# One stored copy of each part of Q, with the rows of the two stacks in the order (part, feature, part)

### Which function is being tuned?

```
x = _ln(src) * (1.0 + scale) + shift
q = (x @ Wq + bq).reshape(B, S, N_HEAD, HEAD_DIM).transpose(0, 2, 1, 3)
k = (x @ Wk + bk).reshape(B, S, N_HEAD, HEAD_DIM).transpose(0, 2, 1, 3)
...
scores = jnp.einsum('bhqd,bhkd->bhqk', q / math.sqrt(HEAD_DIM), k)
scores = scores + attention_bias
scores = jnp.where(src_mask, -jnp.inf, scores.astype(jnp.float32))
probs = jax.nn.softmax(scores, axis=-1).astype(v.dtype)
```

### What was edited?

Q's parts are stored once in place of three times. The load of the Q stack reads every stored row three times in succession, with the 24 rows (part, feature) as the outermost dimension of its source. So the 72 rows of the Q stack come in the order (part of Q, feature, repeat) where they were (part of Q, repeat, feature). The rows of K follow: the scratch of K is laid out as (feature, part, head), its stores write eight separated pieces, and its loads read 24 rows as before, in the order (feature, part of K).

```diff
@@ -300,8 +300,8 @@
         ring = ctx.enter_context(nc.psum_tensor("ring", [P, RING, S], F32))
         ctx_acc = ctx.enter_context(nc.psum_tensor("ctx_acc", [P, S], F32))
 
-        scratch_q = [nc.dram_tensor(f"scratch_q{b}", (2, PARTS, PARTS, P, S), BF16, kind="Internal").ap() for b in range(B)]
-        scratch_k = [nc.dram_tensor(f"scratch_k{b}", (2, PARTS, P, S), BF16, kind="Internal").ap() for b in range(B)]
+        scratch_q = [nc.dram_tensor(f"scratch_q{b}", (2, PARTS, P, S), BF16, kind="Internal").ap() for b in range(B)]
+        scratch_k = [nc.dram_tensor(f"scratch_k{b}", (2, HD, PARTS, H, S), BF16, kind="Internal").ap() for b in range(B)]
 
         def bank_of(item):
             return ring[:, RING_PLACE[item] % RING, :]
@@ -402,10 +402,9 @@
                             sp.wait_ge(last_part_ready, 2 * k + s + 1)
 
                         if s == 0:
-                            sp.dma_start(scratch_q[b][l, p].rearrange("j r n -> r j n"),
-                                         qk_parts[:, p, 0:1, :].to_broadcast([P, PARTS, S])).then_inc(parts_out, 16)
+                            sp.dma_start(scratch_q[b][l, p], qk_parts[:, p, 0, :]).then_inc(parts_out, 16)
                         else:
-                            sp.dma_start(scratch_k[b][l, p], qk_parts[:, p, 1, :]).then_inc(parts_out, 16)
+                            sp.dma_start(scratch_k[b][l, :, p], qk_parts[:, p, 1, :]).then_inc(parts_out, 16)
 
             def load_stacks(step):
 
@@ -413,9 +412,10 @@
                 b = i // IB
                 h0 = (i % IB) * G
                 heads = slice(i * G, (i + 1) * G)
-                src = scratch_q[b][l].rearrange("i j (d h) n -> (i j d) h n", h=H)
-                sp.dma_start(q_stack[0:KP, heads, :], src[:, h0:h0 + G, :]).then_inc(stacks_in[i], 16)
-                src = scratch_k[b][l].rearrange("j (d h) n -> (j d) h n", h=H)
+
+                src = scratch_q[b][l].rearrange("i (d h) n -> (i d) h n", h=H)[:, h0:h0 + G, :].unsqueeze(1)
+                sp.dma_start(q_stack[0:KP, heads, :], src.to_broadcast([PARTS * HD, PARTS, G, S])).then_inc(stacks_in[i], 16)
+                src = scratch_k[b][l].rearrange("d j h n -> (d j) h n")
                 for p in range(PARTS):
                     rows = slice(p * PARTS * HD, (p + 1) * PARTS * HD)
                     sp.dma_start(k_stack[rows, heads, :], src[:, h0:h0 + G, :]).then_inc(stacks_in[i], 16)
```

### What does the profiler show before the change?

The page is one execution under the profiler, slowest core; times in us unless marked ns, Lnnn a source line. Parts: engine busy times, 40 slices in busy tenths (PEclk is TensorE's granted clock), DMA queues, the critical chain, the costliest instruction groups (busy, mean ns, idle before and its releaser), DMA issues.

```text
span 400.7 us, 6706 instructions
## 1 busy us (share of the span) xinstructions
PE 355.0 (89%) x2202; PEld 209.4 (52%) x2202; DVE 288.4 (72%) x1022; ACT 229.6 (57%) x396; POOL 150.0 (37%) x156
## 2 busy tenths in 40 slices
PE   4725689999999999999889999998999999999566
PEld 2314266565656655566546446665566545556132
DVE  2551799879798687599757774999888687895132
ACT  3410265867768653956737457767677664768201
POOL 2205245545454342264434322625546333452010
PEclk9985689999999999999999999999999999999959
DMA  5889999999999840366999631788999654700000
GB/s 164 324 268 240 222 292 303 288 303 336 381 379 308 303 186 1 119 226 235 317 270 244 247 105 62 267 311 280 276 300 334 255 204 164 279 7 0 0 0 28
DMA packets 27571, 88.39 MB, mean 221 GB/s; under 512 B 5064, under 2 KB 15886, under 8 KB 19344
## 3 DMA queue, kind: packets, MB, share of 16 engines
q10 hardware_dynamic: 8936, 61.08, 44.2%
q1 hardware_dynamic: 18600, 26.86, 23.1%
HBM read 81.04 MB, written 6.82 MB: 219 GB/s over the span
## 4 chain that ended last, share of the span: by engine, by line
PE 73%; issue 12%; DVE 6%; DMA 4%; ACT 2%; POOL 1%; SPq 0%; POOLq 0%; ACTq 0%; DVEq 0%
PE ring L843 25%; PE ctx_acc L854 13%; PE score L833 13%; PE ring L745 4%; PE ring L796 3%; PE ring L715 2%; PE ring L701 2%; PE ring L695 2%; DMA k_stack<-scratch_k 2%; PE ring L807 2%; PE ring L753 2%; PE ring L708 1%; PE ring L744 1%; DMA scratch_k<-work 1%; PE ring L862 1%
## 5 line engine op out<-in xcount | busy, mean ns | idle before, releaser
L539 POOL TENSOR_TENSOR bias<-row_max,bias 128x512 f32<-128x512 f32 x128 | 132.3, 1049 | 173.9 <-DVE row_max L1153 173.3
L1153 DVE CUSTOM_DVE_ANT_0 bias<-score,bias 128x512 f32<-128x512 f32 x256 | 166.4, 685 | 20.2 <-issue 18.6
L631 ACT ACTIVATE probs<-ring 128x512 f32<-128x512 f32 x256 | 135.2, 602 | 56.9 <-PE ring L843 54.3
L843 PEld LDWEIGHTS ring<-const,bias 128*128 128x128 f32 x1024 | 114.7, 143 | 35.7 <-issue 25.7
L843 PE MATMUL ring<-const,bias 128*128 128x128 f32 x1024 | 129.2, 276 | 4.2 <-ACT bias L623 3.7
L833 PE MATMUL score<-k_stack,q_stack 73*128 73x512 bf16 x256 | 79.1, 388 | 7.9 <-DVE row_max L1153 7.0
L854 PE MATMUL ctx_acc<-probs,v 128*9 128x512 f32 x512 | 65.6, 594 | 0.0
L623 ACT ACTIVATE bias<-bias,row_max 128x512 f32<-128x512 f32 x64 | 46.0, 721 | 28.0 <-DVE row_max L1153 27.9
L833 PEld LDWEIGHTS score<-k_stack,q_stack 73*128 73x128 bf16 x256 | 28.0, 115 | 51.4 <-DVE row_max L1153 42.9
L1160 DVE TENSOR_SCALAR bias<-bias,row_max 128x512 f32<-128x512 f32 x64 | 46.1, 720 | 0.9
L496 POOL TENSOR_TENSOR rstd<-rstd,minus_half 128x4 f32<-128x4 f32 x10 | 10.3, 1028 | 48.6 <-DVE rstd L961 48.5
(11 more groups left out here) (106 smaller groups left out, 243.3 us busy)
## 6 DMA issues: line engine op xcount, KB each, us to landing
bias<-in_bias_dram ACTq DMA_DIRECT2D x58, 1024.0 KB, 7.7
bias<-in_bias_dram SPq DMA_DIRECT2D x6, 1024.0 KB, 10.1
scratch_q<-work SPq DMA_DIRECT2D x12, 384.0 KB, 3.9
q_stack<-scratch_q SPq DMA_DIRECT2D x16, 288.0 KB
k_stack<-scratch_k SPq DMA_DIRECT2D x48, 96.0 KB
scratch_k<-work SPq DMA_DIRECT2D x12, 128.0 KB, 4.1
w<-in_L_cond_W_dram SPq DMA_DIRECT2D x4, 256.0 KB, 31.5
x<-in_x_t_dram SPq DMA_DIRECT2D x2, 256.0 KB, 2.9
```

The costliest lines, as they stand in the source:

```text
L539: nc.gpsimd.tensor_tensor(tile, top.to_broadcast([P, S]), tile, ALU.subtract).then_inc(shift_pool, 1)
L631: nc.scalar.activation(probs_of(step, j, c), bank_of(("turn", n)), ACT.Exp, scale=-1.0).then_inc(probs_ready, 1)
L843: mm = nc.tensor.transpose(bank[:, t * P:(t + 1) * P], bias[:, head % BIAS_HEADS, t, c * P:(c + 1) * P], ident)
L1153: nc.vector.tensor_tensor_reduce(bias[:, slot, t, :], score[:, m % BANKS, :], bias[:, slot, t, :], 1.0, LOWEST, ALU.add, ALU.max, row_max[ ...
```

### What were the times without the change?

| what | value |
|---|---|
| median of three runs | 408.74 us (404.99 to 410.85) |
| time of the profiled execution | 402.47 us |
| its span | 400.7 us |
| PE busy | 355.0 us (89%) |
| DVE busy | 288.4 us (72%) |
| ACT busy | 229.6 us (57%) |
| DMA traffic | 88.39 MB, mean 221 GB/s |
| HBM written | 6.82 MB |
| DMA packets | 27571 |

### Faster or slower?

Run time went up by 1.1%.

The changed kernel takes 411.35 us (median of 20 runs, 405.72 to 415.36), the kernel before 407.67 us beside it (20 runs, 403.0 to 411.07). The ratio is 1.0107, with a 95% interval of 1.0073 to 1.014: slower by about 1.1%. The ratio leaves out the executions over 1.5% slower than the fastest of the same kernel, so it is not the quotient of the two medians, which is 1.009. The profiled execution took 409.71 us with a span of 407.9 us, where that of before took 402.47 us with 400.7 us.

The account below looks back on a forecast made before the run. The prediction took the kernel as bound by TensorE and VectorE in a fixed, interleaved order. It summed 408.7 - 0.9 (earlier landing) - 0.3 (less contention at the start) = 407.5 us, range 403 to 411.5 us.

Parts of the forecast that it names:

- Only at the turn to the second layer: Second layer's start: the only place on the path, where the last K store takes 4.42 us and the K load 7.21 us.
- The last store lands 1 to 1.5 us earlier.: Turn to second layer: with a third of the Q traffic queued ahead, the last K store lands in about 3 us.
- The loads should cost what they cost now.: Stack loads: 16 Q loads still write 288 KB each and K loads keep 24 rows of 4 KB, so cost is unchanged.
- The earlier landing can give back 0.9 us and no more.: Second layer's first scores: TensorE has other work until 203.55 us and idled only 0.91 us, so the gain stops at 0.9 us.
- The rival: Step 8: pieced K stores or repeating load use fewer DMA engines; scores 5.8 us later, about 414.5 us; chance 0.05.

### Why was the prediction wrong?

The prediction was 407.5 us, slightly faster; the kernel became slower, 411.35 us for 407.67 us. **The main cause is the form of the K stores.** To follow the new order of Q's rows, each 128 KB store of a part of K writes eight separated pieces and not one whole. With K's scratch, stores and loads put back as they were, and Q left as changed, the kernel takes 400.87 us (ratio 0.9888, 0.9834 to 0.9943). With that store alone again in eight pieces, by padding, and the loads in their old order, it takes 412.21 us. The pieces cost about 11 us, and the half of the change that concerns Q gives back about 7.

Step by step:

- *"Only at the turn to the second layer" does the change lie on the path.* Right in the main. The last scores of the first layer start 2.07 us earlier than before in the profiled execution, the first scores of the second start 3.71 us later, four scores on it is 5.93 us, and the rest of the attention keeps that distance. From the first scores of the program to the turn the lead also fell, from 3.37 to 2.07 us, and the cause of that is open.
- *"The last store lands 1 to 1.5 us earlier."* This step failed. Counted from its issue it landed 1.76 us later, after 6.18 us instead of 4.42. The estimate priced the K stores by their bytes, which did not change, and took a shorter queue of Q ahead of them for the whole effect. For the Q half that is true, and more: with K whole, the last store lands in 1.80 us. But the pieced store has a price of its own. With little else in flight, it takes 2.7 us for 1.7.
- *Why this one microsecond becomes four beside the bias.* A bias transfer of 1 MB is issued a few tenths of a us after the last K store. With one stored copy of Q, the whole store gets through ahead of it: issued 0.49 us before the transfer, it landed in 1.80 us; in the last block, issued 0.21 us before one, in 1.88 us. In eight pieces, issued 0.24 us and 0.26 us before one, it took 6.22 and 6.88 us. Being whole is not enough where three copies of Q stand ahead in the queue: with the stores of before, and only the Q load changed, the whole K store issued 0.18 us before a bias transfer took 6.5 us. With the four bias transfers of that stretch cut to 128 KB each, the changed kernel's last store took 3.85 us and the kernel 402.61 us. The loads of the stack, issued once the store has landed, took longer as well: the stack landed 12.6 us after the issue of its Q load, for 8.7 before, and 9.7 us with the bias cut. That is the larger part of the delay.
- *The number of DMA engines.* The changed kernel makes 96 fewer packets under 512 B (5064 to 4968), 8 for each of the 12 K stores, and the semaphore of the stores ends a whole one in 16 steps and a pieced one in 8. By the Trainium skill, DMA: Bandwidth & Descriptors, section "Why a DMA increments its semaphore by 16 and not by 1", each DMA engine that takes part ends with one write to the semaphore, and a DMA runs on the largest number of engines, at most 16, that divides the slowest dimension of both patterns. By that rule a store of 8 by 16 rows runs on 8 engines, and the 96 missing packets agree. Sixteen pieces in place of eight, with the loads reading the same rows, brought the packets back to 5064 and the time to 404.77 us, for 412.21 us. The 4 us that remain above the whole store's 400.87 us belong to the pieces as such. SyncE spends 0.59 us to issue a store in sixteen pieces, 0.67 us in eight and 0.33 us on a whole one; whether this longer issue, beside a bias transfer issued at nearly the same time, is part of the cost was not tried by itself.
- *"The loads should cost what they cost now."* Right for their form, wrong for the changed kernel. The load that repeats rows holds SyncE's queue 0.8 us for 0.36, but with all stores as before it gave 407.22 us (ratio 0.9979, 0.9925 to 1.0034). In the changed kernel the K load that the scores await took 10.79 us for 7.21. With the same Q load and K put back as it was, the stack landed 8.0 us after the issue of its Q load; with the K store in eight pieces and the K loads in their old order, 12.9 us.
- *"The earlier landing can give back 0.9 us and no more."* The size was wrong. The limit came from TensorE's idle time in one profiled execution of the kernel before, 402.47 us long, quicker than any of its 20 timed runs (403.0 us at the least). The profiled execution with K put back is near the limit: of a lead of 2.53 us after the turn, 1.59 us were there before it, so 0.94 us came from it. The medians differ by more, 407.57 to 400.87 us. An ordinary execution seems to wait longer there. The spread points the same way: 404.24 to 412.52 us in 13 runs of before, 399.89 to 402.08 us in 4 runs of the kernel with K put back, whose profile shows no wait for a stack at this turn.
- *The rival.* The prediction named this mechanism as its strongest way to the other side, stores cut into eight pieces on fewer engines, and sized the delay of the second layer's first scores at 5.8 us, by a guess that store and load would take half as long again (17.4 us for 11.63). The profiled executions show 16.97 us for the two and a delay of 5.78 us (3.71 behind and 2.07 ahead before). That it is so close is in part luck: nothing in the trace of before priced it, and the slow clock of TensorE behind the wait, 2.2 us more, was not in it. The chance of 0.05 for slower by over 2% fits the measured 1.1%; the fault was to leave the mechanism out of the sum, where the diff showed an outermost dimension of 8. The time named for it, 414.5 us, is above the measured 411.35 us; the K half without the Q half took 416.24 us.

How the two halves add up: Q alone 0.9888; the K half on top of it 1.022 (1.0107 over 0.9888); the K half alone 1.0282 (1.0186 to 1.0379).

What stays open: in the profiles of the eight kernels (before, changed, and the six of the experiments) the stack at this turn landed either 8 to 9.7 us or 12.5 to 13 us after the issue of its Q load, once 12.5 us with all stores as before. That the bias has a share in it is shown by the cut of the bias; what decides between the two in a single execution isn't shown. Nor is it settled why the first scores of the whole program start between 39.6 and 44.2 us in the profiles of these kernels; the 3.4 us that the changed kernel's profile is ahead there can't be credited to the change.

### What carries over to other kernels?

When a layout in DRAM is changed to suit one load, cost the stores that follow it by their outermost dimension and their number of pieces, and not by their bytes: a store from all 128 partitions to a scratch that is whole for it took 1.7 us here, and 2.7 us as eight pieces. A transfer that the next stage waits for, and that large streaming transfers come close behind, should be one that gets through before they start: issued 0.2 to 0.3 us ahead of 1 MB, the whole store landed in 1.88 us and the one in eight pieces in 6.2 to 6.9 us. And a wait that is short in one profiled execution should be held against the spread of the times before it is taken as the limit of a gain.

### What did the runs show that was not expected?

- Sixteen pieces are slower than one whole store, with the same number of packets in the page (24499 in both) and 16 completions each: 2.3 us for 1.7 with little else in flight, and 5.70 us for 1.80 beside a bias transfer. The last two are not at equal distance from that transfer, 0.14 us and 0.49 us ahead of it.
- While TensorE idles 6.66 us, from 201.50 us on, its granted clock falls to 1.2 GHz, and it stays there from 206.2 to 213.1 us in the trace's clock records, 4.9 us into the new scores. That cost 2.2 us more. In the kernel with the K half alone, which idles 9.69 us, the slow stretch lasts 13.7 us; the one with sixteen pieces, which idles 2.37 us, has none there.
- The Q half of the change, by itself, is worth 1.1% on a path where the profile of before showed 0.91 us of waiting.
